# First stage of a fused attention and routing kernel: the gates' place in the order, and who copies and subtracts

### What does this kernel compute?

```python
# L0 attention: x is (8, 1024, 256), 32 heads of 8
qkv = relu(einsum('bnc,oc->bno', x, qkv_weight))      # q, k, v
v_pad = concatenate([v, ones], axis=-1)
vk = einsum('bnhe,bnhd->bhed', v_pad, k)              # value-key table of each head
vk_q = einsum('bhed,bnhd->bnhe', vk, q)
y = einsum('bnc,oc->bno', vk_q[..., :D] / (vk_q[..., D:] + EPS), proj_weight) + proj_bias
x1 = layernorm(x + y)
# L0 ffn routing
weights = softmax(x1 @ router_w.T + router_b)
topk_vals, topk_idx = top_k(weights, 2)               # gates, experts
```

### What does the change do?

Three things move. `find_gates` gets a unit of its own, "gates", behind "inv" and "split" and ahead of the third projection unit, where it stood at the end of "route". The copy of the 8 gate columns goes from VectorE to ScalarE, ahead of the copy of the high part of the same unit; the wait for `gate_summed` goes with it. The subtraction for `vk_lo` goes from VectorE to GpSimd from the third batch on, at the end of GpSimd's pass, and VectorE waits for the previous one before it writes `vk_m` again.

```diff
@@ -200,11 +200,11 @@
     WIDE = P + BESIDE_V
     BOTH = WIDE + P
     WITH_GATE = C + EXPERTS
-    NEXT, LATE = ("kv", "vk", "vk_lo", "q", "split"), ("ln", "norm", "scaled", "route", "slots", "ids", "inv")
+    NEXT, LATE = ("kv", "vk", "vk_lo", "q", "split"), ("ln", "norm", "scaled", "route", "gates", "slots", "ids", "inv")
     ORDER = [("nd", 0), ("ln", 0), ("nd", 1), ("gate", 0), ("kv", 0), ("kv", 1), ("norm", 0), ("kv", 2), ("kv", 3), ("nd", 2), ("norm", 1), ("mixT", 0),
              ("kv", 4), ("kv", 5), ("scaled", 0), ("proj", 0), ("kv", 6), ("kv", 7), ("nd", 3), ("proj", 1), ("route", 0),
              ("ids", 0), ("vk", 0), ("vk", 1), ("q", 0), ("vk_lo", 0), ("q", 1), ("mixT", 1), ("q", 2), ("q", 3), ("inv", 0),
-             ("split", 0), ("proj", 2), ("proj", 3), ("slots", 0)]
+             ("split", 0), ("gates", 0), ("proj", 2), ("proj", 3), ("slots", 0)]
     PIECES = 4
     START = [("kv", t) for t in range(TILES)] + [("q", 0), ("q", 1), ("vk", 0), ("vk", 1), ("q", 2), ("vk_lo", 0), ("q", 3), ("fold", 0), ("split", 0)]
     assert sorted(START) == sorted([unit for unit in ORDER if unit[0] in NEXT] + [("fold", 0)])
@@ -549,6 +549,11 @@
                 by_tile = last_tile[:].unsqueeze(1).unsqueeze(3).to_broadcast([P, 2, TILES, PLACES])
                 pool.tensor_tensor(last_ids[:, :, 1, :].rearrange("p (a t) n -> p a t n", a=2), last_column[:].rearrange("p (a t) n -> p a t n", a=2), by_tile, ALU.mult).then_inc(last_tiled, 1)
 
+            def vk_low(b):
+                for p in range(CH):
+                    pool.wait_ge(vk_hi_done, CH * b + p + 1)
+                    pool.tensor_tensor(vk_lo[:, p, :], vk_m[:, p, :], f32(vk_hi[:, p, :]), ALU.subtract).then_inc(vk_split, 1)
+
             split_xT(0)
             bias(0)
             split_xT(1)
@@ -557,12 +562,14 @@
             split_xT(2)
             scale_rows(0)
             bias(1)
+            vk_low(2)
             with pool.Fori(1, BATCHES - 2) as i:
                 split_xT(i + 2)
                 scale_rows(i)
                 bias(i + 1)
                 mark_first(i - 1)
                 mark_second()
+                vk_low(i + 2)
             scale_rows(BATCHES - 2)
             mark_first(BATCHES - 3)
             bias(BATCHES - 1)
@@ -591,6 +598,9 @@
                     kind, j = unit
                     if kind == "kv":
                         act.wait_ge(bank_full, number(i, unit) + COUNT["kv"])
+                        if j == 0 and not (isinstance(i, int) and i < 0):
+                            act.wait_ge(gate_summed, i + 1)
+                        act.activation(x_gate[:, j, :], ps[:, bank_of(i, unit), C:KEYS], ACT.Copy)
                         act.activation(kv_hi[:, j, :, 0:P].rearrange("p (a b) n -> p a b n", a=2), both_banks(i, unit), ACT.Relu).then_inc(hi_done, 1)
                     elif kind == "q":
                         copy_hi(unit, 0, q_hi[:, j % CH, bass.ts(j // CH, HALF)], ACT.Relu)
@@ -772,20 +782,18 @@
                     if kind == "kv":
                         hi_n[0] = hi_n[0] + 1
                         v.wait_ge(hi_done, hi_n[0])
-                        if j == 0 and not (isinstance(i, int) and i < 0):
-                            v.wait_ge(gate_summed, i + 1)
-                        v.tensor_copy(x_gate[:, j, :], ps[:, bank_of(i, unit), C:KEYS])
                         hi, lo = (part.rearrange("p (a b) n -> p a b n", a=2) for part in (kv_hi[:, j, :, 0:P], kv_lo[:, j, :, :]))
                         v.scalar_tensor_tensor(lo, both_banks(i, unit), 0.0, f32(hi), ALU.max, ALU.subtract).then_inc(bank_free, COUNT["kv"])
                     elif kind == "q":
                         at = (slice(None), j % CH, bass.ts(j // CH, HALF))
                         split_lo(unit, 0, q_hi[at], q_lo[at], True)
                     elif kind == "vk_lo":
-                        for p in range(CH):
+                        for p in range(CH if isinstance(i, int) and i <= 0 else 0):
                             v.wait_ge(vk_hi_done, CH * (i + 1) + p + 1)
                             v.tensor_tensor(vk_lo[:, p, :], vk_m[:, p, :], f32(vk_hi[:, p, :]), ALU.subtract).then_inc(vk_split, 1)
                     elif kind == "vk":
                         v.wait_ge(bank_full, n + 1)
+                        wait_past(v, vk_split, CH * (i + 1))
                         bank = ps[:, bank_of(i, unit), :]
                         v.tensor_tensor(vk_m[:, j, :], bank[:, 0:WIDE], same_head[:], ALU.mult)
                         v.tensor_tensor(vk_by_lo[:, j, :], bank[:, WIDE:BOTH], same_head[:, 0:P], ALU.mult).then_inc(vk_masked, 1)
@@ -842,10 +850,10 @@
                         scaled(i - 1)
                     elif kind == "route":
                         route(i - 1)
-                        if not (isinstance(i, int) and i >= BATCHES - 1):
-                            find_gates(i - 1)
                         if isinstance(i, int) and i == BATCHES - 1:
                             lanes_at_once(v, in_lane, place, SHARED).then_inc(shared_marked, 1)
+                    elif kind == "gates":
+                        find_gates(i - 1)
                     elif kind == "slots":
                         find_slots(i - 1 + j, ps[:, bank_of(i, unit), :], n)
                         if isinstance(i, int) and i == BATCHES - 1:
```

### Where does the old version spend its time?

One profiled execution on the slowest core, in us unless ns is written; L12 is line 12 of the kernel. 1 busy time (PEld: TensorE's weight loads), 2 busy tenths in 40 slices (PEclk: granted clock), 3 DMA queues, 4 the chain that ended last, 5 costly groups with the idle time before them and its releaser, 6 DMA issues.

```text
span 1860.7 us, 32868 instructions
## 1 busy us (share of the span) xinstructions
PE 1739.0 (93%) x11382; PEld 1560.8 (84%) x11383; DVE 1218.6 (65%) x2951; ACT 869.2 (47%) x1634; POOL 1000.2 (54%) x1367
## 2 busy tenths in 40 slices
PE   7999997599999997999999999998899999999994
PEld 7998897389999986898898898897788888888884
DVE  5788888644444465657767767777566756657664
ACT  4354543333333333556656656644344445444452
POOL 5367787531111044464676676635656666565664
PEclk9999998699999997999999999999999999999998
DMA  3211322322222156011222223201425234243330
GB/s 125 92 68 68 102 80 92 115 78 89 92 91 90 67 165 170 24 47 24 70 47 70 71 46 70 48 25 70 134 81 158 83 110 131 81 148 93 101 133 23
DMA packets 102629, 161.56 MB, mean 87 GB/s; under 512 B 14956, under 2 KB 74820, under 8 KB 101348
## 3 DMA queue, kind: packets, MB, share of 16 engines
q1 hardware_dynamic: 87028, 116.86, 19.5%
q0 software_dynamic: 15472, 43.05, 8.9%
HBM read 123.31 MB, written 36.55 MB: 86 GB/s over the span
## 4 chain that ended last, share of the span: by engine, by line
PE 53%; POOL 10%; DVE 6%; ACT 4%; issue 4%; DMA 2%; SPq 1%; POOLq 0%; DVEq 0%; ACTq 0%
PE c_ps L119 7%; PE c_ps L120 7%; PE c_ps L121 7%; PE b_ps L119 5%; PE b_ps L120 5%; PE b_ps L121 5%; PE c_ps L134 4%; PE c_ps L135 4%; PE c_ps L136 4%; POOL c_more_turned L1875 2%; POOL c_shared_place L1875 1%; ACT c_shared_place L2074 1%; DVE c_neg_max L2222 1%; PE c_ps L2405 1%; POOL c_shared_place L1883 1%
## 5 line engine op out<-in xcount | busy, mean ns | idle before, releaser
L1973 POOL TENSOR_TENSOR c_place<-c_shared_place,c_place 128x512 fp32r<-128x512 f32 x214 | 274.7, 1296 | 195.6 <-ACT c_place L2135 122.6
L1107 POOL DMA_INDIRECT b_xs<-x_rows,expert_tokens x56 | 57.2, 1022 | 194.2 <-PE b_ps L1298 139.0
L119 PE MATMUL c_ps<-c_place 128*128 128x264 f32 (+1 forms) x520 | 152.5, 293 | 6.0 <-DVE c_place L2175 3.6
L120 PE MATMUL c_ps<-c_place 128*128 128x264 f32 (+1 forms) x520 | 148.0, 285 | 0.0
L121 PE MATMUL c_ps<-c_place 128*128 128x264 f32 (+1 forms) x520 | 147.6, 284 | 0.0
L135 PE MATMUL c_ps<-c_downT_lo,c_place 128*128 128x256 f32 x512 | 143.4, 280 | 0.0
L134 PE MATMUL c_ps<-c_downT_hi,c_place 128*128 128x256 f32 x512 | 143.1, 280 | 0.1
L136 PE MATMUL c_ps<-c_downT_hi,c_place 128*128 128x256 f32 x512 | 143.1, 279 | 0.0
L2364 DVE SCALAR_TENSOR_TENSOR c_shared_place<-c_ps,c_shared_place 128x512 f32<-128x512 f32 x128 | 87.7, 686 | 77.6 <-ACT c_shared_place L2125 77.6
L2135 ACT ACTIVATE c_place<-c_shared_place 128x512 fp32r<-128x512 f32 x86 | 54.0, 629 | 158.0 <-DVE c_shared_place L2377 158.0
L119 PE MATMUL b_ps<-b_wout_hi,b_hT_hi 128*128 128x256 f32 x448 | 127.3, 284 | 0.2 <-DVE b_hT_lo L1250 0.2
(11 more groups left out here) (554 smaller groups left out, 6100.9 us busy)
## 6 DMA issues: line engine op xcount, KB each, us to landing
c_turned<-score_rows SPq DMA_DIRECT2D x7, 1280.0 KB, 6.8
b_win_raw<-xT SPq DMA_DIRECT2D x8, 1024.0 KB, 6.8
a_x_rows<-x SPq DMA_DIRECT2D x8, 1024.0 KB, 5.5
x_rows<-a_x SPq DMA_DIRECT2D x8, 1024.0 KB, 4.3
b_win_raw<-w_in SPq DMA_DIRECT2D x7, 1024.0 KB, 5.9
b_wout_raw<-w_out SPq DMA_DIRECT2D x7, 1024.0 KB, 6.6
c_turned<-score_rows SPq DMA_DIRECT2D x9, 768.0 KB, 5.0
expert_results<-b_results SPq DMA_DIRECT2D x13, 512.0 KB, 3.1
```

The costliest lines, as they stand in the source:

```text
L119: pe.matmul(out, lh, rh, start=(j == 0), stop=False)
L120: pe.matmul(out, lh, rl, start=False, stop=False)
L1107: pool.indirect_dma_start(xs[:, t, :], None, d["x1"], bass.IndirectOffsetOnAxis(ap=inv[:, e * TILES + t:e * TILES + t + 1], axis=0), bound ...
L1973: pool.tensor_tensor(hid_lo[:, at, :], square[:, n % RING, :], f32(hid_hi[:, at, :]), ALU.subtract).then_inc(hid_split, 1)
```

### What were the times without the change?

| what | before |
|---|---|
| time, median of 3 runs (lowest to highest) | 1862.46 us (1862.07 to 1866.0) |
| time of the profiled execution / its span | 1862.46 us / 1860.7 us |
| TensorE busy, whole span | 1739.0 us (93%) |
| VectorE, ScalarE, GpSimd busy, whole span | 1218.6 us (65%), 869.2 us (47%), 1000.2 us (54%) |
| between 60 and 300 us: TensorE, VectorE busy of 240 us | 226.67 us, 200.99 us |
| between 60 and 300 us: ScalarE, GpSimd busy of 240 us | 115.99 us, 167.31 us |
| gate column copies on VectorE, between 60 and 300 us | 48, each some 165 ns |
| both vk_lo subtractions of a batch, VectorE, at 215.44 us | 0.52 us |

### What did the forecast say?

TensorE was taken to bound the first stage (226.67 of 240 us busy); a 1.6 us loss per pass, net of 0.5 us gained, over six passes gave about 9.5 us, written 1862.5 + 9 = 1871.5 us, range 1860 to 1878.

### Faster or slower?

New time over old: 1.0096, so slower.

The changed kernel is slower: 1882.61 us in the median of four runs (1878.66 to 1885.55), against 1863.14 us for the kernel before beside it. The ratio is 1.0096, with a 95% interval of 1.0075 to 1.0118. The difference of the medians is 19.5 us; the prediction was 1871.5 us.

A forecast was written before the change was run, and what follows sets the result against it.

The forecast's parts named there:

- TensorE's halt ahead of the third projection unit would go: First stage: TensorE's wait for mix_lo, 9.0 us in 7 waits, goes once the gates move behind inv.
- Moving the gates would leave VectorE the same work, and with the two vk_lo subtractions gone it would gain 0.5 us a pass: VectorE's chain: same gate work, 1.48 us, before the first numerator banks are freed; only the vk_lo pair, 0.52 us, goes.
- TensorE's next halt would be at the third kv unit: First stage: VectorE does the same work before freeing the first numerator banks, so TensorE halts next at the third kv unit.
- ScalarE's wait for the gate sum would delay the norm and the kv copies: Next batch's kv copies on ScalarE: third copy 2.5 us later, first projection another 0.8; TensorE loses 1.6 us net per pass.
- the last sum: Whole kernel: six passes with norm and next batch, 6 x 1.6 = about 9.5 us, then 1862.5 + 9 = 1871.5 us.
- GpSimd has time for vk_lo: GpSimd's pass: it can take the vk_lo pair, 0.52 us, off VectorE's chain.

### Why was the prediction wrong?

The predicted direction was right and the size was half of what came: 9 us forecast, 19.5 us measured.

**TensorE's halt ahead of the third projection unit would go.** Right: its waits for mix_lo, the low part of the turned numerators, fell from 9.0 us to 2.2 us.

**Moving the gates would leave VectorE the same work, and with the two vk_lo subtractions gone it would gain 0.5 us a pass.** This is the step that failed: the moved gates were put at no cost. VectorE's seven gate steps took 3.38 us in the new place where they took 1.48 us in the old one. Two of the three steps that read two tiles in SBUF were held up, from about 0.2 to 0.3 us to 1.2 and 1.1 us, because GpSimd's subtraction for xT_lo, four instructions of 1.25 us that also read SBUF, runs at that time. In the old place they ran beside GpSimd's shorter comparisons and took 0.28 and 0.18 us. With that subtraction held back until the gates were done, they took 0.22 and 0.17 us, and the slots' two-input steps took the stall in their stead (0.81 and 1.21 us); with the gates two units further on, past the subtraction's end, and the gate column copies back on VectorE, the kernel took 1862.81 us, level with the kernel before. The Trainium skill, page SBUF — State Buffer, section Who interferes with whom, states that VectorE and GpSimd share a read port and that a VectorE instruction with two SBUF inputs contends with a GpSimd instruction that reads SBUF; the traces agree, since steps with one input (0.20 to 0.22 us) or one operand in PSUM (0.21 us) were not lengthened beside the same subtraction. I took the gates' duration over from the old place without asking what GpSimd does at the new one. Nor did the 0.5 us come: with the vk_lo subtractions on GpSimd as the only change left, a pass took 37.83 us against 38.04 us, and against 37.73 us without one slow pass of the kernel before.

**TensorE's next halt would be at the third kv unit.** It came earlier and longer: TensorE halted ahead of the next numerators, for the projection's evictions that stand behind the gates on VectorE, 11.2 us in 5 waits, up to 3.3 us. The halt at the third kv unit came in two other kernels: up to 1.4 us with the gates moved behind those evictions, and up to 2.7 us with GpSimd's subtraction held back, where the slots' steps were held up instead.

**What I did not see behind it: TensorE's clock.** After each of these five halts its granted clock was 0.50, 1.2 instead of 2.4 GHz, for some 3 to 7 us; from 60 to 300 us it was 0.96 instead of 0.99. With the gates put back it was 1.00. What the lower clock costs shows in the kernel with the copies back on VectorE and GpSimd's subtraction held back. Four of its passes have the same halt of 2.7 us. Two of them run at half clock for some 3 us after it, and their stretch from the first numerator to the next routing is 1.1 us longer (20.50 and 20.38 us against 19.33 and 19.37 us).

**ScalarE's wait for the gate sum would delay the norm and the kv copies: the third kv copy by 2.5 us, TensorE by 1.6 us a pass, the 0.5 us gained already taken off.** Right in mechanism and near in size. The third kv copy came 3.4 us behind the start of the gate sum, where it had come 0.5 us behind it. The stretch from the first numerator to the next routing grew from 19.15 to 21.20 us, and with the gates put back and the copies left on ScalarE it was 21.28 us, 2.1 us more than before. That kernel took 1875.98 us against 1866.58 us for the kernel before beside it, 9.4 us, about what was forecast for the whole change. Moving the gate sum ahead of the numerators took 1.2 us of the stretch away with all copies still on ScalarE. A slip of 0.5 us is in the last sum: it makes six passes of 1.6 us about 9.5 us, and adds 9.

**GpSimd has time for vk_lo.** Right: alone, that part of the change took 1862.04 us, 0.9984 of the kernel before (0.9971 to 0.9997).

So the main cause of the 19.5 us is two causes that overlap. The gates' two-input steps stall beside GpSimd's subtraction, and ScalarE waits for the gate sum before it copies the first kv unit. Putting back the gates alone gave 1875.98 us, the copies alone 1881.28 us, and both 1862.04 us, all of the loss. Against that last kernel the moved gates alone cost 19.2 us and ScalarE's wait alone 13.9 us, and both together hardly more than the gates. With the stalls in place TensorE comes late to the kv units anyhow, so taking ScalarE's wait away alone uncovers that lateness. Some 3 of the 18.6 us between the two spans lie outside the five passes compared, and no run here ascribes them.

### What carries over to other kernels?

When a chain of small VectorE steps moves, read from the trace what GpSimd does at its new time: steps with two SBUF inputs beside long GpSimd instructions can take several times as long, and the same chain is free behind their end. When a copy moves to another engine, ask which wait comes with it and what else stands behind that wait in the new engine's order; here a copy that put off the next by some 0.07 us took a wait along that delayed a norm and six copies. Two delays that hide each other show hardly anything when only one is undone, so undo both before judging either.

### What did the runs show of the hardware?

- A VectorE step of 64 elements a partition with two SBUF inputs took mostly 1.18 to 1.22 us, and up to 1.36 us, beside GpSimd instructions of 1.25 us, less where it met the end of one (0.57 and 0.81 us), and 0.22 us without them. GpSimd's four subtractions took 5.01 us whether VectorE's steps stalled beside them or not (5.04 us before the change), so only VectorE lost.
- The stall ends with the GpSimd instruction under way: at 222.39 us a step took 0.57 us and ended at 222.96 us, 0.08 us behind the end of the last subtraction (222.88 us).
- Beside GpSimd's short comparisons (0.63 us each, one SBUF tile) the same steps took 0.22 to 0.38 us.
- In the kernel before, halts of TensorE of 1.11 to 1.64 us left the granted clock at 1.00, and one of 1.79 us was followed by some 3 us at 0.50. In the changed kernel halts of 1.96 to 3.28 us were all followed by 0.50. The length of the halt alone does not settle it: with the subtraction held back and the copies on VectorE, halts of 2.70 and 2.71 us were followed by 0.50, and two of 2.69 us left it at 1.00.
